# Windowed attention on 8 cores: probabilities turned by VectorE in 32x32 blocks, heads in quadrants, one softmax per slot

### What is the reference?

```python
def _L0_conv_ref(x, Wq, Wkv, Wo, bo, pos_emb):       # x: (4, 192, 192, 64)
    x = jnp.roll(x, shift=(-4, -4), axis=(1, 2))
    x_inp = x.reshape(nw, L, c)                      # nw windows, L = 64
    q = x_inp @ Wq
    k, v = jnp.split(x_inp @ Wkv, 2, axis=-1)
    ...                                              # to (nw, HEADS, L, DH)
    sim = jnp.einsum('bhid,bhjd->bhij', q * SCALE, k) + pos_emb
    attn = jax.nn.softmax(sim, axis=-1)
    out = jnp.einsum('bhij,bhjd->bhid', attn, v)
    out = out.reshape(nw, L, HEADS * DH) @ Wo + bo
    ...
x = x + _L0_conv_ref(_gn(x), ...)                    # G = 32, eps = 1e-5
```

### Which lines change?

Probabilities of a slot lie in four quadrants of 32 partitions, two heads each, with a head's 64 rows in two pieces of 32. The scores are made in 64x32 tiles of the array (64 instead of 32 products a slot) and the weighted sums in 32x64 tiles (64 instead of 32, two accumulated for each result, into two uses of the ring). The turn is one VectorE instruction over 128x1024, in place of TensorE's turns and ScalarE's copies. Each softmax stage is one instruction per slot over 1024 columns; the half sums are gone. Reads of two banks are one instruction. ScalarE reads all of k after the first pair. The residual is loaded into the output tile, three of them. The order of work is placed anew on all engines, and the output of a step comes two steps later instead of one. The diff, cut to its core:

```diff
-        pos_up = sb("pos_up", [P, HEADS, L])
+        pos_up = sb("pos_up", [P, WIN * HELD, L])
-        e_half = sb("e_half", [P, HEADS, L // 2])
-        probs = sb("probs", [P, 2, HEADS, WIN, L])
+        probs = sb("probs", [P, 2, WIN * HELD, L])          # HELD = 8: set, head of the quadrant, half of its rows
-        pt_sb = sb("pt_sb", [P, HEADS, SETS * L])
+        pt_sb = sb("pt_sb", [P, WIN, SETS, EVEN, 2, 2, ROWS])
...
# GpSimd
-            def below_max(slot, w):
+            def below_max(slot):
-                pool.tensor_tensor(e_in[:, w], s_pos[:, w], row_max[:, w, :, None].broadcast_to([P, HEADS, L]),
+                pool.tensor_tensor(e_in[:, :, :], s_pos[:, :, :], row_max[:, :, None].broadcast_to([P, WIN * HELD, L]),
                                    ALU.subtract).then_inc(sub_made, 1)
-            def half_sums(slot, w):
-                pool.tensor_tensor(e_half[:, :, :], e[:, :, 0:L // 2], e[:, :, L // 2:L], ALU.add).then_inc(half_made, 1)
-            def probabilities(slot, w):
+            def probabilities(slot):
                 wait(pool, inv_made, slot + 1)
-                if slot >= 2:
-                    wait_filled(pool, ("t", slot - 2))
+                wait(pool, pt_made, slot - 1)
+                pool.tensor_tensor(probs[:, par], e_sb[:, par], row_inv[:, par, :, None].broadcast_to(
+                    [P, WIN * HELD, L]), ALU.mult).then_inc(norm_made, 1)
...
# ScalarE
-                for st in range(SETS):
-                    nc.scalar.activation(head_rows(q_sb, pair, st, s), tokens_of(banks_of(use)[st]),
-                                         ACT.Copy).then_inc(free_of(use), 1)
+                nc.scalar.activation(head_rows(q_sb, pair, s), tokens_of(banks_of(use)), ACT.Copy).then_inc(free_of(use), 1)
-            def read_pt(slot, half):
-                nc.scalar.activation(pt_sb[:, half * HALF:(half + 1) * HALF, :],
-                                     banks_of(use)[half][:, :].rearrange("p (h i) -> p h i", h=HALF),
-                                     ACT.Copy).then_inc(free_of(use), 1)
             for step in range(STEPS + 1):
+                exps(slot - 1)
+                read_k(part("k", step, 1))
+                read_q(part("q", step, 0))
+                read_k(part("k", step, 0))
+                read_v(part("v", step, 1))
+                read_o(slot - 3)
+                exps(slot)
+                read_v(part("v", step, 0))
+                read_o(slot - 2)
+                read_q(part("q", step, 1))
+                read_k(part("k", step, 2))
+                read_v(part("v", step, 2))
+                read_o(slot - 1)
+                exps(slot + 1)
+                read_q(part("q", step, 2))
+                read_k(part("k", step, 3))
+                if step % 2 == 0:
+                    high_for_qk(step // 2 + 2)
+                read_q(part("q", step, 3))
+                high_for_v(step + 3)
...
# VectorE
-            def sums(slot, w):
-                if w == 0:
-                    terms = e_sb[:, slot % 2, w]
-                else:
-                    wait(dve, half_made, slot + 1)
-                    terms = e_half[:, :, :]
-                nc.vector.reduce_sum(row_sum[:, w], terms, AX.X).then_inc(sum_made, 1)
+            def sums(slot):
+                wait(dve, exp_made, slot + 1)
+                nc.vector.reduce_sum(row_sum[:, :], e_sb[:, slot % 2], AX.X).then_inc(sum_made, 1)
+            def turn_probabilities(slot):
+                wait(dve, norm_made, slot + 1)
+                if slot >= 1:
+                    wait_filled(dve, ("o", slot - 1, 1))
+                nc.vector.transpose(pt_sb[:, :, :, :, :, :, :].rearrange("p w c e a b n -> p (w c e a b n)"),
+                                    probs[:, slot % 2].rearrange("p x n -> p (x n)")).then_inc(pt_made, 1)
-            for step in range(STEPS + 1):
+            for step in range(STEPS + 2):
+                turn_probabilities(slot - 3)
+                normalise_for_v(step + 3)
+                sums(slot - 2)
+                if step % 2 == 0:
+                    normalise_for_qk(step // 2 + 2)
+                inverses(slot - 2)
+                finish(step - 2)
+                add_positions(slot)
+                maxima(slot)
+                sums(slot - 1)
+                turn_probabilities(slot - 2)
+                inverses(slot - 1)
+                add_positions(slot + 1)
+                maxima(slot + 1)
+                turn_probabilities(slot - 1)
+                sums(slot)
+                inverses(slot)
+                add_positions(slot + 2)
+                maxima(slot + 2)
...
# TensorE
-                for h in range(HEADS):
-                    for w, st in CORNERS:
-                        r = slice(w * DH, (w + 1) * DH)
-                        last = mm(banks_of(use)[w][st * L:(st + 1) * L, h * L:(h + 1) * L],
-                                  q_sb[r, pair % 2, st, tile, h, :], k_sb[r, pair % 2, st, tile, h, :],
-                                  start=True, stop=True)
+                for held in range(HELD):
+                    st, even, a = held // (2 * EVEN), held // 2 % EVEN, held % 2
+                    for quad in range(QUADS):
+                        h = quad * EVEN + even
+                        for w in range(WIN):
+                            r = slice(w * DH, (w + 1) * DH)
+                            last = mm(banks_of(use)[quad * ROWS:(quad + 1) * ROWS, w, held * L:(held + 1) * L],
+                                      q_sb[r, pair % 2, st, tile, h, a * ROWS:(a + 1) * ROWS],
+                                      k_sb[r, pair % 2, st, tile, h, :], start=True, stop=True)
-            def transposes(slot):
...
             def weigh(slot):
+                wait(pe, pt_made, slot + 1)
+                for use in uses:
+                    wait_banks(pe, use)
+                for w in range(WIN):
+                    for even in range(EVEN):
+                        for b in range(2):
+                            last = [None, None]
+                            for quad in range(QUADS):
+                                r = slice(quad * ROWS, (quad + 1) * ROWS)
+                                for st in range(SETS):
+                                    own = banks_of(uses[quad // 2])[st * DH:(st + 1) * DH, quad % 2, 0:WIN * EVEN * L]
+                                    last[quad // 2] = mm(
+                                        own.rearrange("p (s w e t) -> p w e s t", w=WIN, e=EVEN, t=UNIT_TOK)[:, w, even],
+                                        v_sb[r, step % 2, w, even, b, tile, st, :], pt_sb[r, w, st, even, :, b, :],
+                                        start=b == 0, stop=b == 1)
...
-            for step in range(STEPS + 1):
+            for step in range(STEPS + 2):
+                output(step - 2)
                 scores(slot)
+                project(part("k", step, 1))
+                project(part("q", step, 0))
+                project(part("k", step, 0))
+                project(part("v", step, 1))
                 weigh(slot - 3)
                 scores(slot + 1)
+                project(part("v", step, 0))
                 weigh(slot - 2)
+                project(part("q", step, 1))
+                project(part("k", step, 2))
+                project(part("v", step, 2))
                 scores(slot + 2)
                 weigh(slot - 1)
+                project(part("q", step, 2))
+                project(part("q", step, 3))
+                project(part("k", step, 3))
```

More of the change, by code:

```diff
@@ L49 @@
 UNIT_TOK = L // SLICES
-HALF = HEADS // 2
+QUADS = 4
+EVEN = HEADS // QUADS
+ROWS = L // 2
+ROW_SL = SLICES // 2
+ROW_TOK = UNIT_TOK // 2
+HELD = SETS * EVEN * 2
+RES = 3
 SET_TOK = TILES * L
@@ L59, with made_ahead @@
 PARTS = ((0, 0), (1, 0), (0, 1))
-AHEAD = (("v", 0), ("v", 1), ("q", 0), ("k", 0), ("v", 2), ("q", 1), ("k", 1), ("k", 2), ("q", 2), ("q", 3), ("k", 3))
 SLICES_A_STEP = SLICES // 2
-def part_ahead(step, which, steps):
-    kind, n = AHEAD[which]
+FIRST = (("v", 0, 0), ("v", 0, 1), ("q", 0, 0), ("k", 0, 0), ("v", 0, 2)) + tuple(
+    (kind, 0, n) for n in range(1, SLICES) for kind in "qk")
+def made_ahead(kind, step, n, steps):
     if kind == "v":
@@ new lines, in part, with scores, weighted @@
+    def part(kind, step, n):
+        use = made_ahead(kind, step, n, steps)
+        if use is not None:
+            uses.append(use)
+    def scores(slot):
+        if 0 <= slot < TILES * steps:
+            uses.append(("s", slot))
+    def weighted(slot):
+        if 0 <= slot < TILES * steps:
+            uses.append(("o", slot, 0))
+            uses.append(("o", slot, 1))
+    for step in range(steps + 2):
+        slot = TILES * step
+        if 2 <= step:
+            uses.append(("out", step - 2))
+        scores(slot)
+        part("k", step, 1)
+        part("q", step, 0)
+        part("k", step, 0)
+        part("v", step, 1)
+        weighted(slot - 3)
+        scores(slot + 1)
+        part("v", step, 0)
```

(108 more changed lines are left out.)

301 lines of the change are left out of this document (95 added, 206 removed).

### Where does the old version spend its time?

The page is one execution under the profiler, slowest core; times in us unless marked ns, Lnnn a source line. Parts: engine busy times, 40 slices in busy tenths (PEclk is TensorE's granted clock), DMA queues, the critical chain, the costliest instruction groups (busy, mean ns, idle before and its releaser), DMA issues.

```text
span 537.3 us, 31828 instructions; the slowest of 8 cores (529.7 to 537.3 us)
## 1 busy us (share of the span) xinstructions
PE 458.7 (85%) x14074; PEld 346.2 (64%) x14074; DVE 397.8 (74%) x777; ACT 415.1 (77%) x859; POOL 384.7 (72%) x402
## 2 busy tenths in 40 slices
PE   0007879988979999899999989999999999999875
PEld 0003557767767777677778767777677777777764
DVE  2873689768759878768778868877876977886771
ACT  0105869968969989789979879898898988898663
POOL 0003179967967878867978969978778878877892
PEclk9999999999999999999999999999999999999999
DMA  8992641652733634533542453353353444235410
GB/s 227 324 308 74 161 114 46 161 145 49 186 84 99 182 103 111 149 98 92 175 136 87 141 140 108 116 167 97 101 165 97 134 134 134 79 107 151 112 44 32
DMA packets 44169, 69.42 MB, mean 129 GB/s; under 512 B 6016, under 2 KB 39808, under 8 KB 44032
## 3 DMA queue, kind: packets, MB, share of 16 engines
q1 hardware_dynamic: 42336, 66.08, 43.3%
q10 hardware_dynamic: 1696, 1.31, 0.9%
HBM read 24.90 MB, written 4.72 MB: 55 GB/s over the span
## 4 chain that ended last, share of the span: by engine, by line
PE 74%; DMA 7%; issue 6%; POOL 6%; ACT 4%; DVE 1%; SPq 1%; POOLq 0%; ACTq 0%; DVEq 0%
PE ring L769 17%; PE ring L837 13%; PE ring L818 12%; PE ring L804 12%; PE ring L854 11%; PE ring L758 9%; DMA k_sb<-x_ch 6%; POOL e_in L354 2%; POOL probs L373 2%; ACT q_sb L477 1%; DMA v_sb<-v_tok 1%; POOL e_half L364 1%; DVE stats L596 1%; SPq L311 1%; ACT v_tok L501 1%
## 5 line engine op out<-in xcount | busy, mean ns | idle before, releaser
L354 POOL TENSOR_TENSOR e_in<-s_pos,row_max 128x512 f32<-128x512 f32 x144 | 148.2, 1044 | 46.5 <-DVE row_max L668 43.1
L373 POOL TENSOR_TENSOR probs<-e_sb,row_inv 128x512 f32<-128x512 f32 x144 | 147.5, 1045 | 0.8 <-DVE row_inv L686 0.8
L769 PE MATMUL ring<-xqk,w_qkv 64*64 64x384 f16 x2304 | 121.0, 328 | 7.1 <-issue 6.0
L544 ACT ACTIVATE o_sb<-ring 128x512 f32<-128x512 f32 x144 | 79.1, 608 | 36.0 <-PE ring L837 35.3
L659 DVE TENSOR_TENSOR s_pos<-ring,pos_up 128x512 f32<-128x512 f32 x144 | 92.6, 683 | 15.3 <-PE ring L804 14.5
L501 ACT ACTIVATE v_tok<-ring 128x512 f32<-128x512 f32 x144 | 79.0, 609 | 30.1 <-PE ring L758 25.3
L521 ACT ACTIVATE e_sb<-e_in 128x512 f32<-128x512 f32 x144 | 92.3, 665 | 8.1 <-POOL e_in L354 8.1
L837 PEld LDWEIGHTS ring<-pt_sb,v_sb 64*64 64x64 f32 x4608 | 76.1, 135 | 31.8 <-issue 30.4
L837 PE MATMUL ring<-pt_sb,v_sb 64*64 64x64 f32 x4608 | 86.0, 220 | 11.1 <-issue 9.9
L668 DVE TENSOR_REDUCE row_max<-s_pos 128x8 f32<-128x512 f32 x144 | 93.3, 677 | 0.0
L644 DVE COPY k_sb<-ring 128x384 f32<-128x384 f32 x144 | 71.2, 550 | 29.6 <-PE ring L769 29.5
(11 more groups left out here) (41 smaller groups left out, 326.6 us busy)
## 6 DMA issues: line engine op xcount, KB each, us to landing
v_sb<-v_tok SPq DMA_DIRECT2D x192, 192.0 KB, 3.5
k_sb<-x_ch SPq DMA_DIRECT2D x18, 512.0 KB, 9.0
xv_in<-x_steps SPq DMA_DIRECT2D x24, 192.0 KB, 3.9
xqk_in<-x_pairs SPq DMA_DIRECT2D x12, 384.0 KB, 5.3
res<-x_out SPq DMA_DIRECT2D x24, 192.0 KB, 3.8
out<-y_sb SPq DMA_DIRECT2D x24, 192.0 KB, 3.9
k_sb<-wkv ACTq DMA_DIRECT2D x2, 256.0 KB, 9.9
k_sb<-wq ACTq DMA_DIRECT2D x2, 128.0 KB, 8.2
```

What stands on the lines that cost most here:

```text
L354: pool.tensor_tensor(e_in[:, w], s_pos[:, w], row_max[:, w, :, None].broadcast_to([P, HEADS, L]), ALU.subtract).then_inc(sub_made, 1)
L373: pool.tensor_tensor(probs[:, par, :, w, :], e_sb[:, par, w], row_inv[:, par, w, :, None].broadcast_to([P, HEADS, L]), ALU.mult).then_inc( ...
L769: last = mm(banks_of(use)[st][w * DH:(w + 1) * DH, 0:PAIR_TOK], w_qkv[r, w_part, col:col + DH], xqk[r, pair % 2, x_part, w * PAIR_TOK:(w + ...
```

### What were the times without the change?

| | before |
|---|---|
| time, median of 2 | 540.65 us |
| profiled execution: its own time | 539.13 us |
| profiled execution: span of the slowest core | 537.3 us (cores 529.7 to 537.3) |
| TensorE busy: products / weight loads | 458.7 us (85%) / 346.2 us (64%) |
| VectorE busy | 397.8 us (74%) |
| ScalarE busy | 415.1 us (77%) |
| GpSimd busy | 384.7 us (72%) |
| TensorE: scores L804 / weighted sums L837 / turns L818 | 83.3 / 86.0 / 78.8 us |
| GpSimd: half sums L364 | 52.7 us |
| VectorE: whole sums / sums over half sums L680 | 48.7 / 29.7 us |
| granted clock of TensorE | 1.0 of full speed in every stretch read |

### What happened to the run time?

Slower: a run takes 47.8% more time than it did.

The kernel after takes 802.93 us (median of 11 runs, 799.83 to 806.01). Its ratio to the kernel before, taken from the ten runs of that kernel that are now on record (median 544.17 us, 540.38 to 558.29), is 1.478, with a 95% interval of 1.472 to 1.483. Against the 540.65 us of the first two runs it takes 262 us more. The forecast was 512 us, with a range up to 572. In some executions of any kernel the cores of one die show a lower granted clock and take longer, and ratios leave these executions out.

The account below looks back on a forecast made before the run. The prediction took TensorE to bound the kernel: 540.65 - 24 x 1.3 + 6, about 515 us, the 6 for a pipeline one step deeper. It put the likeliest case at 512 us, as GpSimd's shorter work helps, range 488 to 572.

Parts of the forecast that it names:

- TensorE then needs 18.4 us a step: TensorE's time for a loop step of three slots after the change: 20.2 - 3.3 + 1.5 = 18.4 us.
- 3.3 us for the turns: Per step, TensorE no longer turns the probabilities: 1.02 us a slot, with about 0.1 us around it.
- 1.5 us for fixed costs: Per step, a few ns of fixed cost stay for each record of TensorE's smaller products in six blocks.
- the waits between engines: Per step, VectorE and ScalarE come close enough under TensorE that waits appear: 0.5 us allowed.
- About 0.25 us more for each of six blocks: Scores and weighted sums of a step: each block of TensorE products, 1.09 us before, takes about 0.25 us more.
- A record of the small products costs the same 17 ns, about 615 us: Slow rival: each of six blocks doubles to 2.2 us, the step grows by 3.2 us; chance of slower 0.25.
- TensorE bounds the loop before: Loop of the kernel before: the chain of waits runs through TensorE almost without a break, 20.2 us a step.
- VectorE and ScalarE: Both engines end near 400 us of busy time, 16 to 17 us a step, under TensorE.
- merged instructions: On VectorE, merging instructions gives back some 22 us of busy time.
- reading k: Most of VectorE's 71.2 us of reading k moves to ScalarE.

### Why was the prediction wrong?

**The main cause.** The change doubles TensorE's float32 products in scores and weighted sums, and so raises its instructions from 28,148 to 45,428 records. They reach the core in blocks of 256, 16 KB each, one about every 4.1 us: 179 blocks are 179 x 4.14 = 741 us of the 802.93, where 111 blocks were 111 x 4.27 = 474 of 540.65. The difference, 267 us, is about the measured loss of 262. This product alone proves little, as a mean distance times the number of blocks gives the length of the loop whatever bounds it; what counts is that the distance hardly moved between kernels of 107 and of 183 blocks (3.93 to 4.35 us), and grew to 5.79 at 71. With the same columns streamed by half as many products, in the same tiles, order and waits, the kernel took 538.95 us. TensorE's pauses lie at the same place in the count of 256, inside blocks of products, and end 1.40 us after a packet of instructions has landed. Taking most other transfers away gave 30 us only (772.94 us). The pace is one of waiting for a block rather than of moving it: a packet's transfer takes 1.15 us, TensorE enters the block 1.42 us (median) after the landing and never sooner than 1.19, and the next packet starts 1.23 us (median) after that. Together this is 3.8 us, and as a rule only one block is on its way at a time. Why each of these waits is as long as it is was not found out.

**"TensorE then needs 18.4 us a step."** This is the step that failed. By it a step of three slots, 20.2 us before, would get shorter. It added up what the array does: less 3.3 us for the turns, plus 1.5 us for fixed costs of more and smaller products. It counted the products only as array work, and left out that their instructions must arrive. A step has 45,428 / 24 = 1,893 records, 7.4 blocks, so about 31 us at 4.14 us each (1,173 records, 4.6 blocks and 20 us, before). From output block to output block the trace of the kernel after has 30.7 us, the mean of the 17 intervals in its middle; the kernel before has 19.4, so the 20.2 us that the prediction started from were one interval, 0.8 us above the mean. The forecast step was 18.9 us with the waits between engines.

**"About 0.25 us more for each of six blocks."** This was the forecast for the fixed cost of the smaller products, in the six groups of scores and weighted sums of a step. It was too small, but not where the time went: with its instructions there and the granted clock at 1.00, 121 of 128 records of the scores ran in 1.42 us and of the weighted sums in 1.53, so 1.5 to 1.6 us for all, where 1.34 had been forecast and 1.09 was the time before. That is 0.4 to 0.5 us more for each of six, 2.5 to 3.2 us a step, which gives back most or all of the 3.3 us that the turns left free. With 26,996 records each, the kernel with small tiles and 128 columns a product took 538.95 us and the one with 64x64 tiles and 64 columns 534.19, and their single runs overlap. So no cost of the tile size is shown among the 262 us, though the supply may hide one in both.

**"A record of the small products costs the same 17 ns, about 615 us."** The rival on the slow side named a cost for each record, and was right that it is the number of records that counts. It looked for it in the array, where records of the new products cost about 12 ns, and so priced it 190 us too low (615 against 802.93), since all of TensorE's instructions, not those of two stages, are held to the pace of the blocks.

**"TensorE bounds the loop before."** True of its chain, but not for the reason read. The kernel before stood close to the pace of supply: 20.2 us a step was read as array work, but its 4.6 blocks a step, at the 4.14 us of the kernel after, need 19 us. TensorE entered 40 of its 88 blocks in the loop within 1.6 us of their landing, where the kernel after did so for 127 of 156. Its chain shows it too: a pause of 1.35 us put down to issue at 309.26 us, between 56 and 4 records of one block of weighted sums, and 20 such in the loop, 21.7 us together. So taking 78.8 us of turns off TensorE could give little, as they were 1,152 records only, 4.5 blocks. With the whole change but products of 64x64 the kernel took 534.19 us, 1.5% less than before; with half as many of these products, 128 columns each, it took 489.09. The array time that the forecast counted was there, but behind the supply; part of the last gain is work that fewer records save (162.2 instead of 197.1 us busy in scores and weighted sums).

**VectorE and ScalarE.** The forecast for single instructions held: VectorE's turn took 1.245 us (1.2 forecast), maxima over 1024 columns 1.22 us (1.2). Of the totals, both forecast near 400 us, ScalarE's came out at 379.8 us and VectorE's at 433.2, which is 18 us a step and not 16 to 17: merged instructions gave back 14 us and not 22, 8 us of reading k stayed with VectorE, and the rest was not traced. This decided nothing here. Once TensorE's records were few (489.09 us) VectorE was 87% busy and, with GpSimd, the longest part of the chain of waits. The Trainium skill calls VectorE's transpose the fastest for blocks of 32x32 ("VectorE: DVE Perf Modes", Rules for kernel authors). The traces agree only if the way out of PSUM is counted: the turn took VectorE 1.245 us a slot, where TensorE took 1.02 and ScalarE two copies of 648 ns after it. But the layout that it asks for doubled the products, and that is where the time went.

**The clock.** The granted clock fell from 1.00 to 0.80 on the slowest core, after pauses of TensorE, and made the same projections cost more. The lines of both pages, the kernel before first:

```profile
L769 PE MATMUL ring<-xqk,w_qkv 64*64 64x384 f16 x2304 | 121.0, 328 | 7.1 <-issue 6.0
...
L705 PE MATMUL ring<-xqk,w_qkv 64*64 64x384 f16 x2304 | 144.9, 395 | 24.7 <-issue 24.7
```

It is not the main cause: with the products of the kernel before cut in two the clock stayed at 0.93 to 0.96, the blocks came in 4.16 us, as they do here at 0.80 (4.14), and the time was 817.27 us. What the lower clock alone costs the kernel after was not measured.

### What carries over to other kernels?

Count TensorE's instructions beside its columns: here they arrived at about 16 ns each (256 in 4.1 us), while a block of small float32 products used two of them, a product and its weight load, every 12 to 17 ns, so that only longer products between such blocks kept the kernel before at the edge of the supply. When a page shows "issue" ahead of TensorE, number the instructions: in these kernels pauses at one place in every 256 meant that supply was the bound. What helped then was fewer instructions, each with more columns (802.93 to 538.95 us with 72 blocks fewer); less other traffic gave 30 us. A change that took busy time off TensorE but few instructions gave 1.5% (78.8 us of turns, 4 of 111 blocks).

### What did the runs show of the hardware that was not expected?

- Blocks of TensorE's instructions came at a mean distance of 3.93 to 4.35 us in every kernel bound by them, and in the kernel after 3.8 us where other transfers rested against 4.6 where they were busy.
- The packet of the next block of instructions started only after TensorE had entered the block before it, 1.08 to 1.38 us later (medians of eight kernels), also in the one that seldom waited for it (1.14 us at 489.09 us).
- A product of 64x64 cut in two of 32 columns costs nearly as much a piece as the whole (155.6 us for 9,216 records, 83.3 for 4,608); each piece has weight loads of its own in the trace (9,216 of 136 ns).
- VectorE's float32 turn of 128x1024 in blocks of 32x32 took 1.245 us, hardly more than a reduction over as many columns (1.20 and 1.22).
